# Retention layer with a ternary feed-forward: block 0's attention and the transposes behind it placed between the gate projections of blocks 0 and 1

## The diff under test

The prologue keeps the first sixteen groups (Q, K and V of blocks 0 and 1). The eight gate groups go into slots 2 to 9 of iteration 0, one in each, on TensorE and, for their evictions, on ScalarE. VectorE, GpSimd and the DMA queues keep their programs.

```diff
@@ prog_tensor
         def slot(i, k):
+            if i == 0 and 2 <= k < 10:
+                proj(*pro[14 + k])
             if 2 <= i + 1 < NB:
                 proj(i + 1, k)
...
-        for n, (b, gi) in enumerate(pro):
+        for n, (b, gi) in enumerate(pro[:16]):
             proj(b, gi)
@@ prog_scalar
         def slot(i, k):
+            if i == 0 and 2 <= k < 10:
+                evac(*pro[14 + k])
             if 2 <= i + 1 < NB:
                 evac(i + 1, k)
...
-        for n, (b, gi) in enumerate(pro):
+        for n, (b, gi) in enumerate(pro[:16]):
             evac(b, gi)
```

## What the kernel has to compute

```python
n = layernorm(x)
q, k = rope(n @ Wq, n @ Wk); v = n @ Wv; g = n @ Wg
# retention in chunks, with a state S that decays by gamma of each head
o = (q * dq) @ S + ((q @ k.T) * Dmat) @ v
S = gC * S + (k * dkv).T @ v
o = o * rsqrt(mean(o * o) + 1e-5) * g_norm_w * silu(g)
x = x + layernorm(o @ Wo)
h = silu(conv3(bit_linear(layernorm(x), w1)))      # int8-like activations,
x = x + layernorm(bit_linear(h, w2))               # ternary weights
```

## Baseline

| what | value |
|---|---|
| time before, median of 3 runs | 2543.12 us |
| lowest and highest of the 3 | 2276.93 and 2547.44 us |
| the profiled execution, its own time | 2274.57 us |
| its span, on the slowest core (core 5) | 2273.0 us |
| spans of the 8 cores | 2254.0 to 2273.0 us |
| granted TensorE clock of core 5, mean | 0.965 |
| TensorE busy | 2062.0 us, 91% of the span |
| VectorE, ScalarE, GpSimd busy | 73%, 57%, 20% |
| shares of the chain that ended last: PE, DMA, DVE | 61%, 9%, 8% |

### One profiled run, no edit

How to read it: one execution, slowest core, us unless ns; L and a number is a source line. 1 busy time by engine, 2 the same in 40 slices (tenths; PEclk the granted TensorE clock), 3 DMA queues, 4 the chain that set the end, 5 groups by cost and what they waited for, 6 DMA issues and landing times.

```text
span 2273.0 us, 37804 instructions; the slowest of 8 cores (2254.0 to 2273.0 us)
## 1 busy us (share of the span) xinstructions
PE 2062.0 (91%) x11890; PEld 1048.8 (46%) x11890; DVE 1661.2 (73%) x2295; ACT 1304.0 (57%) x1885; POOL 455.5 (20%) x591
## 2 busy tenths in 40 slices
PE   4759999999998999999997679899999999999997
PEld 1335544444454555445443434344444444444554
DVE  2156777787887888888884677678787777777774
ACT  1337777566676655566654666555555555555541
POOL 1022332324232323324231010000000000000102
PEclk9879999999999999999998999999999999999999
DMA  9924665555555454444533321111212111211123
GB/s 182 181 68 136 177 189 153 137 188 164 185 173 175 150 155 124 135 133 128 149 94 122 112 57 33 31 29 47 47 47 47 47 47 47 47 42 37 38 56 74
DMA packets 82994, 237.60 MB, mean 105 GB/s; under 512 B 8667, under 2 KB 21211, under 8 KB 82671
## 3 DMA queue, kind: packets, MB, share of 16 engines
q1 hardware_dynamic: 65247, 184.85, 24.8%
q0 software_dynamic: 17552, 50.34, 13.7%
HBM read 201.60 MB, written 50.34 MB: 111 GB/s over the span
## 4 chain that ended last, share of the span: by engine, by line
PE 61%; DMA 9%; DVE 8%; issue 8%; DVEq 5%; ACT 5%; POOL 2%; SPq 1%; ACTq 0%; POOLq 0%
PE PS L873 19%; PE PS L760 17%; PE PS L631 15%; PE PS L730 4%; DMA WST<-w1t 2%; DMA X<-x 2%; DMA WBIG<-wg 2%; ACT X L983 2%; DVEq L1233 2%; DVE RP L1271 1%; DMA CTB<-tk 1%; PE PS L715 1%; DMA LNB<-xqs 1%; PE PS L670 1%; DVEq L1217 1%
## 5 line engine op out<-in xcount | busy, mean ns | idle before, releaser
L631 PE MATMUL PS<-WBIG,XT 128*128 128x512 bf16 x3072 | 748.3, 391 | 29.8 <-DMA WBIG<-wg 9.1
L873 PE MATMUL PS<-WBIG 128*128 128x512 fp8e4 (+2 forms) x2112 | 495.4, 379 | 6.2 <-DVE WBIG L1457 6.2
L631 PEld LDWEIGHTS PS<-WBIG,XT 128*128 128x128 bf16 x3072 | 296.5, 100 | 349.0 <-issue 69.7
L873 PEld LDWEIGHTS PS<-WBIG 128*128 128x128 bf16 (+2 forms) x2112 | 224.3, 107 | 234.6 <-issue 12.1
L760 PE MATMUL PS<-WST,WBIG 128*128 128x512 bf16 (+2 forms) x1280 | 250.4, 340 | 11.5 <-DVE RP L1326 5.3
L730 PE MATMUL PS<-WBIG,OGT 128*128 128x512 bf16 x1024 | 245.4, 383 | 15.9 <-DVE WBIG L1424 15.2
L760 PE MATMUL PS<-XL,WBIG 128*128 128x512 bf16 x1024 | 244.7, 383 | 3.6 <-DVE RP L1326 3.6
L1020 ACT ACTIVATE QKS<-PS,CB,CW 128x510 f32<-128x510 f32 (+2 forms) x192 | 139.6, 727 | 156.9 <-PE PS L760 156.9
L1317 DVE SCALAR_TENSOR_TENSOR QKS<-PS,CW,QKS 128x510 f32<-128x510 f32 (+2 forms) x192 | 131.9, 687 | 119.8 <-ACT QKS L1020 119.1
L1161 DVE TENSOR_TENSOR ABM<-PS,MSK 128x512 bf16<-128x512 f32 x128 | 86.9, 689 | 165.4 <-PE PS L648 165.2
L760 PEld LDWEIGHTS PS<-WST,WBIG 128*128 128x128 fp8e4 x1280 | 124.5, 99 | 120.8 <-issue 20.5
(11 more groups left out here) (134 smaller groups left out, 3022.0 us busy)
## 6 DMA issues: line engine op xcount, KB each, us to landing
WST<-w1t SPq DMA_DIRECT2D x64, 512.0 KB, 5.0
WST<-w2t SPq DMA_DIRECT2D x64, 512.0 KB, 4.9
XL<-x SPq DMA_DIRECT2D x32, 512.0 KB, 6.3
CTB<-tq SPq DMA_DIRECT2D x32, 512.0 KB, 3.9
CTB<-tk SPq DMA_DIRECT2D x32, 512.0 KB, 5.3
X<-x POOLq DMA_DIRECT2D x32, 512.0 KB, 5.7
x1s<-X SPq DMA_DIRECT2D x32, 512.0 KB, 3.3
xqs<-XQ SPq DMA_DIRECT2D x32, 256.0 KB, 2.1
```

The costliest lines, as they stand in the source:

```text
L631: mm = t.matmul(bank(n % 3), XT[:, (b % 2) * D + c * 128: (b % 2) * D + (c + 1) * 128], W[:, c * wm + off:c * wm + off + 512], start=(c == ...
L873: mm = t.matmul(obank(o)[0:m, hf * 512:(hf + 1) * 512], ych(w, c, 128 * j, 128 * j + m), W2F[:, c * 1024 + hf * 512: c * 1024 + (hf + 1) * ...
```

## Forecast, written ahead of the run

The start was taken as bound by the gate weights' transfer, with TensorE nearly always busy from iteration 1 on. Starting iteration 1 some 12.4 us earlier gives 2274.57 less 12.4, about 2262 us; stated as 2263 us, range 2254 to 2272 us.

## Measured

The kernel needs nearly the same time, 0.43% less.

The kernel became faster by 0.43%: the ratio to the kernel before is 0.9957, 95% interval 0.9939 to 0.9974. Of a kernel of some 2275 us that is 9.8 us, with an interval of 5.9 to 13.9 us. (Some executions of either kernel ran with a lower granted clock on a die, as the 2543.12 us shown before; the comparison leaves them out.)

A forecast was written before the change was run, and what follows sets the result against it.

The forecast's parts named there:

- The mechanism: Start of the kernel: most of block 0's attention, put between gate groups, fills TensorE's idle time before 97.26 us; no work added.
- the decay of the state: GpSimd, before iteration 1: free by the time the state is added, it needs 1.89 us and ends at 107.9 us.
- the last gate group of block 0: Second of four groups behind 97.26 us: the remaining chain hangs on it; ends about 102.5 us, evicted by about 103.5 us.
- the state's sum: VectorE, behind that eviction: gating (1.22 us), then adding the state (1.28 us), done at 106.0 us.
- the 15.2 us idle for the scaled output weights: TensorE before 159.70 us: the 15.21 us wait hangs on iteration 1, not the load, so it moves along; nothing given back.
- mixing functions on ScalarE: ScalarE: one table load is needed in all, so mixing the functions should be free.
- TensorE is nearly always busy from iteration 1 on: From iteration 1 to the end: TensorE hardly idles, so a shift of the start should reach the end.
- 12.4 us forecast: Start of iteration 1: block 2's projections begin at about 111.3 us instead of 123.73 us, some 12.4 us earlier.
- The rival that did not come: Iteration 1: broken-up bursts leave TensorE at half clock, its 20 us take some 18 more, ending near 2280 us; no separate chance.

## Looking back

### Why the prediction was right

The forecast was 2263 us (2254 to 2272), some 12 us less than before; the profiled execution took 2266.01 us, and the ratio gives 9.8 us less. The mechanism was right; one term of its sum, the decay of the state, was put at half of what it took.

**The main cause.** Before the change TensorE stood idle for the second half of the gate weights until 98.3 us (mean of the cores), worked off four gate groups on either side of that wait, and only then began block 0's attention, with no other work left to put beside it. After it, the attention's scores and outputs are done before those weights arrive, and the start of iteration 1 moves from 124.15 to 114.16 us. From the start of the second half to iteration 1 it was 25.8 us and is 15.1 us. That it is the place in front of the wait that pays was shown by two kernels. With the attention in one unmixed piece between the two halves of the gate groups, the distance from the first gate group to iteration 1 shrank by 11.05 us, no less than by the change's 10.35 us. With the attention's outputs mixed among the last four groups, behind the wait, it shrank by 2.70 us, and the time of that kernel (0.9987 of the kernel before, 0.9969 to 1.0006) can't be told from no change.

**What held.** The forecast let the chain hang on the last gate group of block 0 rather than on the attention: the gating indeed waits for that eviction and begins at 104.38 us on core 5, and the state's sum ends at 106.8 us where 106.0 us was forecast; the second half of the weights came 0.7 us later there (97.94 against 97.26 us). It said that the 15.2 us idle for the scaled output weights would move along and not grow or shrink: they are 15.2 us in both kernels, and the projection behind them moved by 10.4 us. It said that mixing functions on ScalarE costs no table loads: there is one in all, of 1.3 us, as before. And it held that TensorE is nearly always busy from iteration 1 on, so that an earlier start reaches the end: 10.0 us at iteration 1, 9.8 us (5.9 to 13.9) at the end, an interval that would also hide a loss of up to 4 us on the way.

**The term that was mis-sized.** The decay of the state on GpSimd was put at 1.89 us, its duration before. It took 3.81 us. Before, VectorE's scaling of the output waited for GpSimd's power operation, as the decay did, and started 0.19 us behind the decay's start; now the power operation was done early, the scaling started at 106.72 us, 0.23 us ahead of the decay, and the decay finished late. With the scaling held back behind the decay, that took 1.90 us again on every core, and the stretch from the state's sum to the key transposes shrank from 6.22 to 4.30 us. Of the 12.4 us forecast this takes 1.9. Most of the rest is the weights: the second half started 0.76 us later in the mean of this execution (99.08 against 98.32 us), and 12.4 - 1.9 - 0.8 is 9.7 us, beside the 10.0 us that the transposes moved. The decay costs more than its own 1.9 us: with it short again, TensorE idled 1.9 us instead of 3.9 us in front of the key transposes, took block 2's first group at full clock on six of eight cores, and reached the output projection 3.4 us sooner behind the first gate group (61.0 against 64.4 us in the mean).

**The rival that did not come.** The forecast priced a TensorE left at half clock through iteration 1 at 2280 us. On core 5 the first group of block 2 takes 3.62 us after the change as before it, which is half clock (1.2 GHz) after the idle time in front of it; the third takes 1.89 us, full clock (2.4 GHz). So on core 5 half clock lasts for little more than one group, as it did before the change. From block 2's first projection to the output projection it is 36.0 us in both kernels (149.84 - 113.83 and 159.70 - 123.73).

### What to carry to other kernels

When an engine waits for a load, look for work that needs only what has landed already, and put it in front of the wait in that engine's fixed order; here, how finely it was mixed mattered much less than the side of the wait (0.7 us of distance against some 8). Ask then which chain is the last one afterwards, and price it anew: an operation that was never in competition before, since both waited for the same thing, may now meet another engine's. A duration read from a trace holds only with the neighbours that it had there.

### What the runs showed that was not expected

**VectorE's and GpSimd's products block each other whole, and the one that starts second pays.** In VectorE's timeline of the kernel before, core 5:

```profile
118.83 3.84 DVE L1308 TENSOR_TENSOR OT<-OT,SS 128x2048 bf16<-128x2048 bf16 x1 [2.11 <-POOL SS L575]
```

GpSimd's decay had begun at 118.64 us and took its 1.89 us; the scaling began 0.19 us behind it and took 3.84. After the change the scaling began first and took 2.29 us, and the decay 3.81. The lone times are 2.29 us and, with the scaling held back, 1.90 us. Before, the decay had 1.70 us to go when the scaling began, and the scaling took 1.55 us more than alone; after, the scaling had 2.06 us to go and the decay took 1.91 us more. That is nearly the whole of what the first had left, not a slower pace for both. A small product shows the same: before the change GpSimd's first step on the sums (line 570, 128x16) began at 114.56 us, under VectorE's gating (114.32 us, 1.22 us), and took 1.03 us; after it, with VectorE free, it took 0.20 us. The Trainium skill, SBUF — State Buffer, under "Who interferes with whom", has it so: a VectorE instruction with two SBUF inputs contends with a GpSimd instruction that reads SBUF, and the order of issue decides who blocks. These rows agree. The waiting is counted as busy time of the one that waits, so a page shows it as a longer instruction and not as idle.

**TensorE's clock gave back part of what the attention cost.** With the attention in one piece directly in front of the second half of the gate groups, TensorE did not idle, and the next gate group took 1.89 us (core 5); in the kernel after the change it came behind 2.16 us of idle time and took 3.16 us. The granted clock of core 5 from 97 to 106 us was 1.00 with the attention in one piece and 0.81 in the changed kernel:

```profile
97.00:106.00 9.00, 8.18 (x75) 4.61 (x74) 6.19 (x8) 6.35 (x11) 2.72 (x5) 1.00 1.07 150
```

```profile
97.00:106.00 9.00, 8.06 (x48) 3.51 (x49) 3.90 (x3) 2.47 (x5) 3.12 (x2) 0.81 1.08 159
```

(Table by stages, core 5: the stretch, its length, busy us and instructions of TensorE's matmuls, its weight loads, VectorE, ScalarE and GpSimd, then granted clock, DMA share and GB/s; the first is the kernel with the attention in one piece, the second the changed one.) Whether the kernel with the attention in one piece ends earlier than the changed one is open: their intervals (0.9912 to 0.9961 and 0.9939 to 0.9974) overlap.
